# A fused attention and feed-forward kernel: setup passage, turn order and first quantisation rearranged

**Trace summary.** One profiled execution on the slowest core, in us unless ns is written; L12 is line 12 of the kernel. 1 busy time (PEld: TensorE's weight loads), 2 busy tenths in 40 slices (PEclk: granted clock), 3 DMA queues, 4 the chain that ended last, 5 costly groups with the idle time before them and its releaser, 6 DMA issues. The chain is left out here.

```text
span 1168.1 us, 17211 instructions
## 1 busy us (share of the span) xinstructions
PE 1077.4 (92%) x6249; PEld 516.2 (44%) x6249; DVE 934.9 (80%) x1304; ACT 744.7 (64%) x1185; POOL 559.3 (48%) x414
## 2 busy tenths in 40 slices
PE   5988899999998999999998869999999999799997
PEld 4544344444444444444444434444444444344443
DVE  5796889888998889888897668888888888656664
ACT  4677677887778778787765445564454544555551
POOL 2067898888987898878986500000000000022232
PEclk9998999999999999999999989999999999899999
DMA  9036767987779877797756638998687220799997
GB/s 306 26 45 142 153 156 163 216 191 153 175 168 220 180 156 175 184 196 154 167 117 128 143 137 221 308 236 263 201 267 229 63 64 19 282 298 308 312 257 108
DMA packets 307006, 212.82 MB, mean 182 GB/s; under 512 B 283880, under 2 KB 284393, under 8 KB 295530
## 3 DMA queue, kind: packets, MB, share of 16 engines
q1 hardware_dynamic: 300394, 194.94, 64.2%
q0 software_dynamic: 4752, 16.78, 7.8%
q10 hardware_dynamic: 1776, 0.01, 0.1%
HBM read 78.63 MB, written 64.25 MB: 122 GB/s over the span
## 5 line engine op out<-in xcount | busy, mean ns | idle before, releaser
L927 PE MATMUL work<-xqT,W_T 128*128 128x512 bf16 x1024 | 234.7, 381 | 4.5 <-DVE hs L1727 3.7
L541 POOL TENSOR_TENSOR Pl<-Pr,Ph 128x1232 f16<-128x1232 f32 x64 | 161.9, 2530 | 12.6 <-DMA PT_lo<-Pl 7.5
L962 PE MATMUL work<-Wd_T,hq 128*128 128x512 bf16 x704 | 154.4, 383 | 6.4 <-DVE hq L1776 6.4
L927 PEld LDWEIGHTS work<-xqT,W_T 128*128 128x128 bf16 x1024 | 97.7, 98 | 133.3 <-issue 10.8
L604 POOL PARTITION_ALL_REDUCE gmr<-gm x1 | 0.4, 352 | 323.2 <-DVE gm L1758 323.2
L534 POOL TENSOR_TENSOR Pr<-Pr,r 128x1232 f32<-128x1232 f32 x64 | 148.2, 2315 | 5.0
L1283 ACT ACTIVATE sil<-work,wsc 128x512 f32<-128x512 f32 x128 | 87.7, 686 | 97.6 <-PE work L927 95.1
L1727 DVE SCALAR_TENSOR_TENSOR hs<-work,wsc,sil 128x512 f32<-128x512 f32 x128 | 95.6, 747 | 44.0 <-ACT sil L1283 44.0
L1445 DVE TENSOR_REDUCE mx<-score 128x8 f32<-128x616 f32 x128 | 100.4, 784 | 18.6 <-PE score L778 18.5
L1732 DVE TENSOR_REDUCE hmax<-hs 128x1 f32<-128x1024 f32 x96 | 108.6, 1131 | 3.3
L962 PEld LDWEIGHTS work<-Wd_T,hq 128*128 128x128 bf16 x704 | 69.2, 98 | 91.8 <-issue 10.4
(11 more groups left out here) (227 smaller groups left out, 2265.7 us busy)
## 6 DMA issues: line engine op xcount, KB each, us to landing
h_dram<-hs SPq DMA_DIRECT2D x20, 1408.0 KB, 7.8
hl<-h_dram SPq DMA_DIRECT2D x15, 1408.0 KB, 11.9
xs<-in_x SPq DMA_DIRECT2D x16, 1024.0 KB, 5.1
out_x<-xs SPq DMA_DIRECT2D x16, 1024.0 KB, 4.9
x<-out_x SPq DMA_DIRECT2D x16, 1024.0 KB, 11.3
out_x<-y POOLq DMA_DIRECT2D x16, 512.0 KB, 12.5
out_x<-y_more POOLq DMA_DIRECT2D x15, 512.0 KB, 12.9
hl_more<-h_dram SPq DMA_DIRECT2D x5, 1408.0 KB, 11.4
```

The lines of the kernel that those rows point to most:

```text
L541: nc.gpsimd.tensor_tensor(by_head(Pl[:, n, :H * KEYS], KEYS), by_head(Pr[:, j, :]), by_head(Ph[:, n, :H * KEYS], KEYS), ALU.subtract).then ...
L927: last = nc.tensor.matmul(psum, W_T[:, k, kb, it * P:(it + 1) * P], xqT[:, half, kb, :], start=(kb == 0), stop=(kb == DB - 1))
L962: last = nc.tensor.matmul(work[:, 2 * half + s, :], hq[:, half, it, s * P:(s + 1) * P], Wd_T[:, it, :], start=(it == 0), stop=(it == IB - 1))
```

**Starting point.**

| | before |
|---|---|
| median of 3 runs | 1169.22 us (1169.06 to 1171.61) |
| profiled execution | 1169.86 us, span 1168.1 us |
| granted TensorE clock, mean | 0.982 |
| PE busy | 1077.4 us (92%) |
| DVE busy | 934.9 us (80%) |
| ACT busy | 744.7 us (64%) |
| POOL busy | 559.3 us (48%) |

**Reference program.**

```python
def reference(x, ctx, mask, g_xattn, g_ffn, wq, bq, wk, bk, wv, bv, wo, bo, clip_x, clip_down, w_gate, w_up, w_down):
    # x: 4 x 2048 x 512 float32; ctx: 4 x 77 x 512; 16 heads of 32; hidden size 1408
    def cross_attention(q, k, v, mask):
        query, key, value = heads(q @ wq.T + bq), heads(k @ wk.T + bk), heads(v @ wv.T + bv)
        scores = einsum('bhqd,bhkd->bhqk', query, key) / sqrt(32)
        attn = softmax(where(mask == 0, -1e9, scores))
        return merge(einsum('bhqk,bhkd->bhqd', attn, value)) @ wo.T + bo
    def act_quant(x, clip):            # one scale for the whole tensor
        scale = sigmoid(clip) * max(abs(x)) / 127
        return clip_to_int8(round(x / scale)) * scale
    def ffn(x):
        xq = act_quant(x, clip_x)
        gate = xq @ weight_quant(w_gate).T
        up = xq @ weight_quant(w_up).T
        h = act_quant(silu(gate) * up, clip_down)
        return h @ weight_quant(w_down).T
    x = x + tanh(g_xattn) * cross_attention(layernorm(x), ctx, ctx, mask)
    return x + tanh(g_ffn) * ffn(layernorm(x))
```

**Modification.**

- The transposes of the value weight wait for the four query blocks one by one, not for all four.
- The value images of batches 2 and 3 move from before turn 1 to behind its second and third score halves. ScalarE's order, in which it copies these images and then makes the sums of chunk 2, stays.
- The load of x for chunk 3 is issued behind chunk 0's transposes of P.
- In each turn DVE does the residual of tile 1 of chunk c-1 ahead of the last softmax half of chunk c. In the last turn PE makes four score halves before the first values, and DVE's fourth softmax half comes ahead of two splits of the attention output.
- In the serial passage three small operations on 64 columns become one set on 62 columns, between the last residuals, and one on 2 columns. The scaling of the weight factors moves behind the first quantised rows. Of these rows, tiles 0 and 2 are cast on ACT and tiles 1 and 3 on DVE; before, DVE cast them two at a time.

```diff
--- before.py
+++ after.py
@@ -247,6 +247,7 @@
         b1_step, b1_pow, b1_red, xq_scaled = map(sem, ("b1_step", "b1_pow", "b1_red", "xq_scaled"))
         xq_step, xq_made, xqt_go, xqt_in, xqt_mm, xqt_first = map(
             sem, ("xq_step", "xq_made", "xqt_go", "xqt_in", "xqt_mm", "xqt_first"))
+        xq_cast = sem("xq_cast")
         x2_in = [sem(f"x2_in{n}") for n in range(2)]
         gu_mm, sil_made, h_made, h_max = map(sem, ("gu_mm", "sil_made", "h_made", "h_max"))
         h_stored = [sem(f"h_stored{n}") for n in range(KEPT)]
@@ -398,9 +399,6 @@
                 if 1 <= c < CH - 1:
                     transpose_x(c + 1)
                 for j in range(4):
-                    if c == 0 and j == 3:
-                        sp.wait_ge(set_ev, 25)
-                        load_x(3)
                     if j == 1:
                         if c % CB == CB - 1 and c < CH - 1:
                             sp.wait_ge(s_mm, 8 * c + 8)
@@ -410,6 +408,8 @@
                             load_gate_up(c - 1)
                     transpose_p(c, j, 0)
                     transpose_p(c, j, 1)
+                if c == 0:
+                    load_x(3)
 
             for c in range(CH):
                 turn(c)
@@ -598,7 +598,7 @@
 
             nc.gpsimd.partition_all_reduce(gmr[:, 0:1], gates[:, 0:1], P, bass.bass_isa.ReduceOp.max).then_inc(b1_red, 1)
             pool.wait_ge(b1_red, 1)
-            pool.wait_ge(b1_step, 4)
+            pool.wait_ge(b1_step, 7)
             nc.gpsimd.partition_all_reduce(gmr[:, 0:1], gm[:, 0:1], P, bass.bass_isa.ReduceOp.max).then_inc(b1_red, 1)
             pool.wait_ge(b2_step, 1)
             nc.gpsimd.partition_all_reduce(gmr[:, 1:2], gm[:, 1:2], P, bass.bass_isa.ReduceOp.max).then_inc(b2_red, 1)
@@ -636,8 +636,10 @@
                 wait(pe, set_ev, n - 3)
                 return work[:, n % 4, :]
 
-            def transposed(src, rows, blocks):
+            def transposed(src, rows, blocks, freed=None):
                 for kb in range(DB):
+                    if freed is not None:
+                        pe.wait_ge(freed, kb + 1)
                     psum = take()
                     for m in range(blocks):
                         last = nc.tensor.transpose(psum[:, m * rows:(m + 1) * rows],
@@ -660,8 +662,7 @@
 
             def value_weights():
                 pe.wait_ge(wv_in, 16)
-                pe.wait_ge(q_lo, DB)
-                transposed(swv, P, DB)
+                transposed(swv, P, DB, freed=q_lo)
 
             def value_images(b, first=0, last=DB):
                 pe.wait_ge(band_made, 1)
@@ -838,7 +839,11 @@
             def turn(c):
                 scores(c, 0)
                 scores(c, 1)
+                if c == 1:
+                    value_images(2)
                 scores(c, 2)
+                if c == 1:
+                    value_images(3)
                 scores(c, 3)
                 values(c - 1, 0)
                 scores(c, 4)
@@ -856,8 +861,8 @@
                 scores(c, 0)
                 scores(c, 1)
                 scores(c, 2)
+                scores(c, 3)
                 values(c - 1, 0)
-                scores(c, 3)
                 values(c - 1, 1)
                 scores(c, 4)
                 scores(c, 5)
@@ -898,8 +903,7 @@
             queries(1, 0, DB)
             value_images(0, 2, DB)
             queries(1, DB)
-            for b in range(1, B):
-                value_images(b)
+            value_images(1)
             for c in range(1, CH - 1):
                 turn(c)
             last_turn(CH - 1)
@@ -935,6 +939,7 @@
             pe.wait_ge(w_in, 16 * IB)
             pe.wait_ge(x2_made, 4 * CH)
             for half in range(2):
+                pe.wait_ge(xq_cast, half + 1)
                 pe.wait_ge(xq_made, half + 1)
                 into = score[:, 2 + half, :].bitcast(bf16)
                 for kb in range(DB):
@@ -1270,7 +1275,7 @@
                                     scale=-1.0, accum_out=stat2[:, 1, t]).then_inc(ln2_dev, 1)
 
 
-            act.wait_ge(b1_step, 2)
+            act.wait_ge(b1_step, 5)
             nc_a.activation(rstd2[:], newt[:, 0, :], ACT.Sqrt).then_inc(b1_pow, 1)
             act.wait_ge(b1_red, 2)
             nc_a.activation(scl[:, 6:7], gmr[:, 0:1], ACT.Sqrt).then_inc(b1_pow, 1)
@@ -1305,6 +1310,9 @@
                     if down is not None and it == 8:
                         weight_cast(IB + down, I, wi8_d, wbf_d)
 
+            for j in (0, 2):
+                act.wait_ge(xq_step, j + 1)
+                nc_a.activation(xq[:, j], xq_i8[:, j], ACT.Copy).then_inc(xq_cast, 1)
             act.wait_ge(xqt_mm, 1)
             nc_a.activation(xqT[:, 0, :, :2 * P], score[:, 2, :].bitcast(bf16).rearrange("p (a k) -> p a k", a=DB),
                             ACT.Copy).then_inc(xqt_first, 1)
@@ -1520,8 +1528,8 @@
                 if 2 <= c <= IB + 1:
                     weight_rates(c - 2, 2)
                 sums(c, 2)
+                residual(c - 1, 1)
                 softmax(c, 7)
-                residual(c - 1, 1)
                 residual(c - 1, 2)
                 residual(c - 1, 3)
                 whole_sums(c, 3)
@@ -1535,9 +1543,9 @@
                 softmax(c, 0)
                 softmax(c, 1)
                 softmax(c, 2)
+                softmax(c, 3)
                 o_low(c - 1, 0)
                 o_low(c - 1, 1)
-                softmax(c, 3)
                 whole_sums(c, 0)
                 o_low(c - 1, 2)
                 o_low(c - 1, 3)
@@ -1654,6 +1662,16 @@
                 dve.wait_ge(ln2_dev, 4 * c + j + 1)
                 v.tensor_reduce(stat2[:, 2, 4 * c + j:4 * c + j + 1], dv_last[:, j, :], AX.X, ALU.max).then_inc(ln2_max, 1)
 
+            def ratios(a, b, n):
+
+                dve.wait_ge(ln2_max, c + b - 4 * c)
+                t = slice(a, b)
+                v.tensor_scalar(ve2[:, t], stat2[:, 1, t], 1.0 / D, EPS, ALU.mult, ALU.add).then_inc(b1_step, 1)
+                dve.wait_ge(b1_step, n + 1)
+                v.reciprocal(newt[:, 0, t], ve2[:, t]).then_inc(b1_step, 1)
+                dve.wait_ge(b1_step, n + 2)
+                v.tensor_tensor(newt[:, 1, t], newt[:, 0, t], stat2[:, 2, t], ALU.mult).then_inc(b1_step, 1)
+
             for half in range(2):
                 tiles = slice(2 * half, 2 * half + 2)
                 for g in range(G):
@@ -1666,49 +1684,44 @@
                     residual(c, j)
                     if j:
                         last_maximum(j - 1)
+                    if j == 2:
+                        ratios(0, 4 * c + 2, 0)
             last_maximum(3)
 
 
 
-            dve.wait_ge(ln2_max, c + 4)
-            v.tensor_scalar(ve2[:], stat2[:, 1, :], 1.0 / D, EPS, ALU.mult, ALU.add).then_inc(b1_step, 1)
-            dve.wait_ge(b1_step, 1)
-            v.reciprocal(newt[:, 0, :], ve2[:]).then_inc(b1_step, 1)
-            dve.wait_ge(b1_step, 2)
-            v.tensor_tensor(newt[:, 1, :], newt[:, 0, :], stat2[:, 2, :], ALU.mult).then_inc(b1_step, 1)
-            dve.wait_ge(b1_step, 3)
+            ratios(4 * c + 2, 4 * CH, 3)
+            dve.wait_ge(b1_step, 6)
             v.tensor_reduce(gm[:, 0:1], newt[:, 1, :], AX.X, ALU.max).then_inc(b1_step, 1)
             dve.wait_ge(b1_pow, 1)
-            newton(rstd2[:], ve2[:], newt[:, 0, :], rstd2[:], b1_step, 4)
+            newton(rstd2[:], ve2[:], newt[:, 0, :], rstd2[:], b1_step, 7)
             dve.wait_ge(b1_pow, 2)
             v.reciprocal(scl[:, 7:8], scl[:, 6:7]).then_inc(b1_step, 1)
-            dve.wait_ge(b1_step, 8)
+            dve.wait_ge(b1_step, 11)
             v.scalar_tensor_tensor(scl[:, 7:8], scl[:, 7:8], gmr[:, 0:1], scl[:, 6:7],
                                    ALU.mult, ALU.add).then_inc(b1_step, 1)
-            dve.wait_ge(b1_step, 9)
+            dve.wait_ge(b1_step, 12)
             v.tensor_scalar(scl[:, 0:1], scl[:, 7:8], gates[:, 2:3], 0.5 / QMAX, ALU.mult, ALU.mult).then_inc(b1_step, 1)
-            dve.wait_ge(b1_step, 10)
+            dve.wait_ge(b1_step, 13)
             v.reciprocal(scl[:, 1:2], scl[:, 0:1]).then_inc(b1_step, 1)
-            dve.wait_ge(b1_step, 11)
+            dve.wait_ge(b1_step, 14)
             v.tensor_scalar(rstd2[:], rstd2[:], scl[:, 1:2], None, ALU.mult).then_inc(b1_step, 1)
-            dve.wait_ge(w_step, WS * IB)
-            v.tensor_scalar(wsc[:], wsc[:], scl[:, 0:1], None, ALU.mult).then_inc(xq_scaled, 1)
-            dve.wait_ge(b1_step, 12)
-            dve.wait_ge(xq_scaled, 1)
+            dve.wait_ge(b1_step, 15)
 
 
             def quantise_tile(c, j):
                 if j == 0:
                     dve.wait_ge(x2_in[c % 2], 16 * (c // 2) + 16)
                     wait(dve, xq_made, 2 * c)
+                    if c == 1:
+                        dve.wait_ge(xq_cast, 2)
                 t = tiles_of(4 * c + j, 1)
                 v.tensor_scalar(xq_i8[:, j, :], x2[:, c % 2, j, :], stat2[:, 0, t], rstd2[:, t],
                                 ALU.subtract, ALU.mult).then_inc(xq_step, 1)
 
```

(12 more changed lines are left out.)

**Forecast.** Bound taken as chains between PE, ACT, DVE and POOL in attention, small DVE steps in the serial passage. Terms -0.7 - 2 + 0.3 - 1.25 = -3.65 us gave 1165.5 us, 8 in 10 between 1161.8 and 1168.6.

**After the run.** New time over old: 0.9936, so faster.

| | before | changed |
|---|---|---|
| median | 1169.75 us (1169.06 to 1171.61, 5 runs) | 1162.92 us (1160.92 to 1164.64, 5 runs) |
| ratio | | 0.9936, 95% interval 0.9924 to 0.9948 |
| profiled execution, span | 1168.1 us | 1161.0 us |

What follows compares the result with a forecast made beforehand.

Steps and rivals of the forecast that it cites:

- The setup: Setup through turn 1: value-weight transposes released block by block end about 2.2 us sooner, part given back; net -0.7 us.
- The turns: Attention turns: residual in front removes most of PE's first wait before queries; 0.15 us a turn over 14 turns, -2 us.
- The last turn: Last attention turn: fourth score half fills a DVE gap, but next exponential still waits and values start later; +0.3 us.
- The serial passage: Until first gate product: reciprocal and weight scaling -0.65 us, side-by-side casts 0.35 us each half; together about -1.25 us.
- The strongest rival: In 14 turns the delayed exponential exceeds ACT's slack, about 0.7 us each: +10 us, near 1177 us; slower given 0.09.

**Why the prediction was right, and where it was too small.**

The forecast was 1165.5 us, 3.7 us less than the median of 1169.22 us then known, with a range of 1161.8 to 1168.6 us. The kernel took 1162.92 us, 7.5 us less by the ratio. Direction and range held, near the lower end of the range; the sum was half of what was measured.

The main cause of the outcome is two changes of order: DVE's residual of tile 1 ahead of the last softmax half in each turn, and the order of the last turn. In the stretches that they shorten PE waits less, and in two places the granted clock, which had fallen to 0.50 behind the long wait, now stays at 1.00. With the residual moved and nothing else changed the kernel took 4.4 us less (ratio 0.9962, 0.9950 to 0.9974); with only the last turn reordered 3.9 us less (0.9967, 0.9956 to 0.9979). The setup alone gave a ratio of 0.9987 and the serial passage alone 0.9983. The four add up to 11.8 us and not to 7.5. Each is uncertain by 1.3 to 2 us either way, and the sum of the four by some 3 us, so the difference of 4.3 us is only in part explained. Part of what each wins may be a clock that another wins too; that is not shown. With all parts but the new last turn the kernel took 5.3 us less (2.2 to 8.2), so the last turn is worth about 2.2 us there by the timed runs and 2.9 by the stretch.

In the steps below the traces are compared in stretches between the same instructions, from the issue of the DMA that stores the keys (at 39.37 us in the kernel before, at 40.09 in the changed one), since the start-up ahead of it differs between executions.

- **The setup: -0.7 us forecast, -0.6 us in the trace, but the agreement is in part luck.** The step said that transposes of the value weight, released block by block, end 2.2 us sooner, the first softmax with them, and that most of it is given back in turn 1. The first softmax subtraction came 2.5 us sooner after the key store. ACT ended its copies of the value images 6.5 us behind the last query split instead of 5.1, where 1.5 us more were forecast, and DVE's first sum of turn 1 came only 0.6 us sooner (69.74 us after the key store instead of 70.37). But 1.6 of the 2.5 us are the clock: in the kernel before these transposes ran at 1.2 GHz, and in an execution with the same setup code in which they ran at 2.4 GHz DVE's sum came after 68.73 us, sooner than in the changed kernel. With the setup part alone it came after 68.54 us; the kernel with all parts had a stretch at the lower clock from about 71.7 to 75.1 us that the setup alone had not. What the setup gains by its order is some 0.2 us at the same clock.
- **The turns: -2 us forecast, -4.3 us in the trace. The term was mis-sized because a wait was left out.** The step said that the residual moved to the front takes away most of PE's wait for it before the queries, at 0.15 us a turn. For turns 2 to 14 it was right: the residual wait of PE (4.4 us) went, the delayed exponential used up ACT's slack (ACT's first query copy had waited 6.8 us for PE in these turns, and no longer does; both between 141 and 610 us), and 2.25 us were won, 0.17 us a turn. Other kernels with this reorder won 3.5 us there (the reorder alone) and 1.3 us (all parts but the last turn), 0.27 and 0.1 us a turn, so how near 0.17 came to the forecast is partly luck. But the prediction took its waits from 141 us on. Turn 1 had one wait of 2.72 us for the same residual, and behind it the granted clock stood at 0.50 from about 129.2 to 132.6 us. The reorder cut the wait to 1.16 us, the clock stayed up, and the stretch from DVE's first sum of turn 1 to turn 2 took 30.60 instead of 32.63 us. The residual order alone gave 30.64, every kernel without it 32.38 to 32.74: these 2.0 us go with the reorder alone. How it divides between the shorter wait (1.56 us) and the clock is open, since no kernel had the long wait at the upper clock.
- **The last turn: +0.3 us forecast, -2.6 us in the trace. Wrong side.** The step said that the fourth score half only fills a gap of DVE and pushes the values (the products of the softmax with the value images) back. The values did start 0.5 us later against the turn's start, but they waited for a DMA transpose anyway, and PE's wait shrank from 2.08 to 1.06 us. Before, the granted clock fell to 0.50 behind the long wait and the first value half took 3.6 us, against 2.05 us at the upper clock. Eight useless score products put into the same wait, in the old order, kept the clock at 1.00 and took 1.7 us out of this stretch; the kernel with only the last turn changed gained 1.2 us more there, with the score half that no longer stands between the two value halves. End to end the useless products gave nothing that could be measured (0.9999, 0.9985 to 1.0012), so how much of the clock's share survives to the end stays open; that the reorder as a whole does is shown by its own timing.
- **The serial passage: -1.25 us forecast, -1.21 us to the first gate product, less behind it.** The step's own terms, 0.65 us and twice 0.35 us, make 1.35 us and not 1.25. The reciprocal fell from 0.55 to 0.17 us and the two casts ran side by side, 0.63 us on ACT and 0.43 on DVE, as told. Against four more executions of the old passage the gain up to the gate product is 1.6 us. But PE enters the gate products at the lower clock, and in the changed kernel it made more of them at it: the first 16 took 6.10 us instead of 5.29. The step left this out. From the last residual to the first gate product that goes into the score bank (a second output buffer) the three kernels with the new passage took 16.00 to 16.24 us, the five without it 16.31 to 17.82 (means 16.14 and 16.95, so 0.8 us less; against the one profile of before, 16.59, it is 0.4).
- **The strongest rival** was that the delayed exponential would cost 0.7 us in each of 14 turns. It did not: every kernel with the reorder was faster over turns 2 to 14 (480.52 to 482.70 us) than every one without it (483.23 to 484.57), and ACT's waits for PE before the first query copy are gone.

The two misses are of different kinds. The wait in turn 1 stood outside the stretch from which the prediction took its waits, and was worth 2.0 us. In the last turn the sum had no term for the clock of the products behind PE's wait; it came out 2.9 us away from its term, of which the useless products put 1.7 us down to the clock.

A low clock did not cost time everywhere. The new setup gave turn 1 two long waits of PE, of 3.02 and 3.71 us where the kernel before had 1.52 and 0.68, with the clock at 0.50 from about 99.0 and from about 112.6 us:

```profile
97.98 0.61 PE L825 MATMUL work<-PT_hi,Vb 128*32 128x512 f16 x8 [3.02 <-DMA PT_lo<-Pl]
...
111.52 0.39 PE L625 MATMUL work<-WoT_hi,oT_hi 128*128 128x512 f16 x1 [3.71 <-DVE oT_lo L1480]
```

The second lies behind DVE's first sum of turn 1. Yet from that sum to turn 2 this kernel took 30.60 us, and the one with the old setup and the same residual order, in which the clock stayed up there, 30.64.

**What to carry to other kernels.**

Read the granted clock next to the waits of the matmul engine that lie on the critical path, and not next to the very longest alone: in the last turn here one microsecond less of waiting went with 2.6 us less of time. Take the list of waits over the whole stage that a change touches, the first and the last turn above all, since they differ from the steady ones. And align two traces at an instruction behind the start-up, then compare stretch by stretch, with more than one execution of the old code: a stretch that every kernel with one edit shortens, and no other, belongs to that edit, even where timed medians cannot tell. The setup here shows the other case: one execution of the old code was as fast as the new.

**What the runs showed of the hardware.**

The granted clock fell to 0.50 behind waits of PE of quite different length, and not each time, so that the length of one wait did not decide it. Two score products show it, one in the kernel before behind 1.68 us (the granted clock is 0.50 in the microseconds from 515 on), one in the changed kernel behind 1.90 us (1.00 from 511 to 513 us):

```profile
514.76 0.32 PE L625 MATMUL score<-Kbd,qT_hi 128*128 128x308 f16 x1 [1.68 <-DVE qT_lo L1435]
514.90 0.44 PE L626 MATMUL score<-Kbd,qT_hi 128*128 128x308 f16 x1
```

```profile
510.96 0.30 PE L625 MATMUL score<-Kbd,qT_hi 128*128 128x308 f16 x1 [1.90 <-DVE qT_lo L1443]
511.10 0.29 PE L626 MATMUL score<-Kbd,qT_hi 128*128 128x308 f16 x1
```

In the changed kernel a wait of 1.49 us, ending at 362.15 us, had the granted clock at 0.50 behind it. The value-weight transposes stood behind the same wait of 2.31 us in the same code, in the kernel before and in the one with only the last turn changed:

```profile
43.69 3.49 PE L643 MATMUL work<-ident,swv 128*128 128x128 f32 x16 [2.31 <-issue]
```

```profile
43.74 1.94 PE L643 MATMUL work<-ident,swv 128*128 128x128 f32 x16 [2.31 <-issue]
```

The second ran at 2.4 GHz. This alone makes 1.6 us of difference from the key store to the first softmax subtraction (8.22 against 9.85 us) between executions of the same instructions. Of the five kernels with this setup code the clock fell here in four. By the Trainium skill (TensorE: Matmul & The Clock Gate, section "What's actually happening") the number of slow matmuls at a kernel's start differs between runs of one kernel; these two rows, 43 us into the kernel, show the same kind of difference.

Products of 512 columns follow each other at 0.43 us at the lower level (two of turn 1's query products in the kernel before start at 129.73 and 130.16 us) and at 0.216 us at the upper one (eight into the score bank take from 690.72 to 692.45 us before the change). The Trainium skill (the same page, section "Wait — 56ns, not 53.3ns?") gives 426.7 and 215.7 ns; the trace agrees.
